# Turning the gates four rounds, and taking the second product two units, behind the first products

**Profile.** How to read it: one execution, slowest core, us unless ns; L and a number is a source line. 1 busy time by engine, 2 the same in 40 slices (tenths; PEclk the granted TensorE clock), 3 DMA queues, 4 the chain that set the end, 5 groups by cost and what they waited for, 6 DMA issues and landing times.

```text
span 3422.1 us, 56840 instructions
## 1 busy us (share of the span) xinstructions
PE 2832.9 (83%) x20625; PEld 1578.7 (46%) x20625; DVE 1910.4 (56%) x3756; ACT 1786.7 (52%) x2707; POOL 1190.6 (35%) x1528
## 2 busy tenths in 40 slices
PE   6858998888888898888888888888888888888724
PEld 3434544544445444445445454444544444444412
DVE  3326664655656564655656564655656564756222
ACT  1123665556565555555565565555565555555513
POOL 2171141432516161433416161523416160505151
PEclk9777998899999898999899999988999899998857
DMA  6325423332424223333323323333324224331112
GB/s 169 113 68 107 75 45 91 65 110 60 114 50 109 58 67 99 66 100 65 106 49 95 72 67 101 69 97 64 108 50 110 57 61 104 64 84 46 59 33 78
DMA packets 379500, 274.18 MB, mean 80 GB/s; under 512 B 211712, under 2 KB 359376, under 8 KB 379232
## 3 DMA queue, kind: packets, MB, share of 16 engines
q1 hardware_dynamic: 331934, 214.55, 26.3%
q0 software_dynamic: 46400, 55.54, 6.3%
q10 hardware_dynamic: 898, 0.47, 0.1%
HBM read 154.42 MB, written 114.74 MB: 79 GB/s over the span
## 4 chain that ended last, share of the span: by engine, by line
PE 53%; DVE 16%; issue 12%; ACT 7%; POOL 7%; DMA 3%; SPq 1%; DVEq 0%; POOLq 0%; ACTq 0%
PE ps L1484 48%; DVE negm L1234 5%; ACT big L1021 3%; DVE hh L1389 3%; PE ps L1779 2%; POOL parts L795 2%; DVE gg L1402 2%; DVE ga L1400 1%; PE ps L1748 1%; DVE hh L1391 1%; POOL xs_scratch L787 1%; PE ps L1571 1%; ACT xTs L1037 1%; DMA h_scratch<-h0t 1%; DVE hh L1392 1%
## 5 line engine op out<-in xcount | busy, mean ns | idle before, releaser
L1234 DVE TENSOR_REDUCE negm<-ps 125x1 f32<-125x750 f32 x1152 | 1071.8, 935 | 892.5 <-PE ps L1484 887.6
L1021 ACT ACTIVATE big<-ps 125x750 f32<-125x750 f32 x1152 | 911.2, 793 | 414.0 <-PE ps L1484 410.0
L1484 PE MATMUL ps<-ks,qs 96*125 96x375 bf16 x2304 | 620.5, 354 | 85.6 <-issue 33.9
L1484 PE MATMUL ps<-qs,ks 99*125 99x375 bf16 x2304 | 626.7, 355 | 21.5 <-DVE negm L1234 16.8
L1484 PE MATMUL ps<-big,V 125*32 125x188 f32 (+1 forms) x9216 | 622.6, 348 | 0.1
L1043 ACT ACTIVATE h1s<-ps,wsc 128x768 f32<-128x768 f32 (+2 forms) x208 | 182.3, 876 | 512.0 <-PE ps L1484 512.0
L689 POOL TENSOR_TENSOR h0t<-h0t,onrm 125x384 f32<-125x384 f32 x48 | 48.2, 1004 | 1021.6 <-DVE onrm L1265 1021.6
L1484 PEld LDWEIGHTS ps<-ks,qs 96*125 96x125 bf16 x2304 | 291.5, 146 | 239.1 <-issue 87.8
L1484 PEld LDWEIGHTS ps<-qs,ks 99*125 99x125 bf16 x2304 | 256.7, 141 | 310.5 <-issue 218.6
L795 POOL DMA_INDIRECT parts<-ys_scratch,dest x192 | 239.9, 1250 | 305.5 <-DMA ys_scratch<-parts 251.7
L1484 PEld LDWEIGHTS ps<-big,V 125*32 125x32 f32 x9216 | 191.9, 111 | 328.0 <-issue 307.5
(11 more groups left out here) (225 smaller groups left out, 3856.7 us busy)
## 6 DMA issues: line engine op xcount, KB each, us to landing
hx<-xs_scratch SPq DMA_DIRECT2D x48, 768.0 KB, 4.9
ys_scratch<-parts SPq DMA_DIRECT2D x144, 192.0 KB, 1.9
qs<-qk_scratch SPq DMA_DIRECT2D x288, 93.8 KB, 3.6
ks<-qk_scratch SPq DMA_DIRECT2D x288, 93.8 KB, 4.3
qk_scratch<-parts SPq DMA_DIRECT2D x32, 562.5 KB, 8.6
h_scratch<-h0t SPq DMA_DIRECT2D x16, 562.5 KB
hn<-h_scratch SPq DMA_DIRECT2D x16, 562.5 KB
h0t<-h_scratch SPq DMA_DIRECT2D x16, 562.5 KB
```

The lines of the kernel that those rows point to most:

```text
L1021: nc.scalar.activation(halves(probs[:, i % 2, h, :]), slot(s, TP), ACT.Exp).then_inc(exp_done, 1)
L1234: V_.tensor_reduce(negm[:, n:n + 1], slot(s, TP), axis=AX.XY, op=MAX, negate=True).then_inc(max_done, 1)
L1484: return nc.tensor.matmul(o, l, r, start=start, stop=stop)
```

**Timings so far.**

| | before |
|---|---|
| median of 3 runs | 3431.79 us (3423.55 to 3432.41) |
| profiled execution | 3423.9 us, span 3422.1 us |
| TensorE busy | 2832.9 us (83%), granted clock 0.895 of full speed |
| VectorE busy | 1910.4 us (56%) |
| ScalarE busy | 1786.7 us (52%) |
| GpSimd busy | 1190.6 us (35%) |
| chain that ended last | PE 53%, DVE 16%, issue 12%, ACT 7%, POOL 7%, DMA 3% |

**Reference program.**

```python
h = tok(x)                                   # window, DFT, mel, log, DCT, projection: (16, 750, 192)
h = h + attn(layernorm(h))                   # 12 heads of 16, softmax over 750 frames
n = layernorm(h)
w, idx = gate(n, gate_w, gate_b)             # softmax, best 2 of 4 groups, best 2 of 8 experts
def expert(x, W1, B1, W3, B3, W2, B2):       # for each expert, and the shared one
    g = swiglu((x @ W1 + B1) * (x @ W3 + B3))  # min/clip at 7, xg * sigmoid(1.702 xg) * (xl + 1)
    return g @ W2 + B2
h = h + sum_k w[k] * expert_idx[k](n) + shared(n)
```

**Patch.** In the middle of the list G stands four rounds behind its H instead of two, and the second product in X is that of the unit two back instead of one back. The last tiles of a batch's units in section 0 move from round 11 to round 13, those of the shared units in section 1 from round 4 to round 6. The order of stores and loads in the queue of SyncE follows. The list of the last batch (`routed`) stood so already and is not changed.

```diff
--- before.py
+++ after.py
@@ -81,24 +81,27 @@
     if section == 2 and routed:
         put(after, 3, ("X", SH, None, -1))
         for r in range(7):
-            unit(5 + 3 * r, SH + r, SH + r + 1, SH + r - 1 if r > 0 else None, -1)
-            if r < 6:
-                put(after, 7 + 3 * r, ("G", SH + r, -1))
+            unit(5 + 3 * r, SH + r, SH + r + 1, SH + r - 2 if r > 1 else None, -1)
+            if r < 5:
+                put(after, 9 + 3 * r, ("G", SH + r, -1))
     if section == 0 and routed:
-        put(after, 1, ("G", SH + 6, -2))
+        put(after, 0, ("G", SH + 5, -2))
         for r in range(7, 10):
-            unit(3 * r - 19, SH + r, SH + r + 1 if r < 9 else None, SH + r - 1, -2)
-            put(after, 3 * r - 17, ("G", SH + r, -2))
-        put(after, 11, ("X", None, U - 1, -2))
+            unit(3 * r - 19, SH + r, SH + r + 1 if r < 9 else None, SH + r - 2, -2)
+            put(after, 3 * r - 18, ("G", SH + r - 1, -2))
+        put(after, 10, ("X", None, U - 2, -2))
+        put(after, 11, ("G", U - 1, -2))
+        put(after, 13, ("X", None, U - 1, -2))
     if section == 0 and shared:
         unit(19, 0, None, None, -1)
-        put(after, 21, ("G", 0, -1))
-        unit(22, 1, None, 0, -1)
+        unit(22, 1, None, None, -1)
+        put(after, 23, ("G", 0, -1))
     if section == 1 and shared:
-        put(after, 0, ("G", 1, -1))
-        unit(1, 2, None, 1, -1)
-        put(after, 3, ("G", 2, -1))
-        put(after, 4, ("X", None, 2, -1))
+        unit(1, 2, None, 0, -1)
+        put(after, 2, ("G", 1, -1))
+        put(after, 3, ("X", None, 1, -1))
+        put(after, 4, ("G", 2, -1))
+        put(after, 6, ("X", None, 2, -1))
     return inside, after
 
 
@@ -126,9 +129,10 @@
 
 
     d = -2
-    rest = [[("G", SH + 6, d), ("H", SH + 7, d), ("X", SH + 8, SH + 6, d)],
-            [("G", SH + 7, d), ("H", SH + 8, d), ("X", SH + 9, SH + 7, d)],
-            [("G", SH + 8, d), ("H", SH + 9, d), ("X", None, SH + 8, d), ("G", SH + 9, d), ("X", None, SH + 9, d)]]
+    rest = [[("G", SH + 5, d), ("H", SH + 7, d), ("X", SH + 8, SH + 5, d)],
+            [("G", SH + 6, d), ("H", SH + 8, d), ("X", SH + 9, SH + 6, d)],
+            [("G", SH + 7, d), ("H", SH + 9, d), ("X", None, SH + 7, d), ("G", SH + 8, d), ("X", None, SH + 8, d),
+             ("G", SH + 9, d), ("X", None, SH + 9, d)]]
     d = -1
     prep = [("F", 0), ("F", 1), ("F", 2), ("H", 0, d), ("F", 3), ("H", 1, d), ("G", 0, d), ("X", None, 0, d), ("H", 2, d),
             ("G", 1, d), ("X", None, 1, d), ("G", 2, d), ("X", None, 2, d)]
@@ -568,7 +572,7 @@
                 if b >= 1:
                     load_stacks(b, 2)
                 if b >= 2:
-                    for r in range(6, 9):
+                    for r in range(5, 9):
                         store_rows(b - 2, r)
                 if b >= 1:
                     load_hA(b)
@@ -590,17 +594,16 @@
                 if b + 1 < B:
                     load_stacks(b + 1, 1)
                 if b >= 1:
+                    load_rows_rest(b - 1, 2)
                     store_rows(b - 1, 0)
-                    load_rows_rest(b - 1, 2)
+                    load_rows_rest(b - 1, 3)
                     store_rows(b - 1, 1)
-                    load_rows_rest(b - 1, 3)
                     store_rows(b - 1, 2)
-                    store_rows(b - 1, 3)
                 if b + 1 < B:
                     load_maxrows(b + 1, 0)
                 if b >= 1:
+                    store_rows(b - 1, 3)
                     store_rows(b - 1, 4)
-                    store_rows(b - 1, 5)
 
             load_hP(1)
             load_hA(0)
@@ -616,7 +619,7 @@
             store_v(1)
             for b in range(B):
                 body(b)
-            for r in range(6, 10):
+            for r in range(5, 10):
                 store_rows(B - 2, r)
             load_rows(B - 1)
             load_rows_rest(B - 1, 2)
```

**Estimate beforehand.** TensorE was taken to set the pace, idled chiefly by the turn of the gates. The sum was 3432 - 256 + 60 + 45 - 30 = about 3250 us, 8 in 10 between 3185 and 3335.

**Outcome.** The kernel now needs 7.3% less time.

The changed kernel takes 3171.56 us (median of 4 runs, 3168.11 to 3190.32) where the kernel before takes 3427.67 us beside it: a ratio of 0.9273 between the means, interval 0.9221 to 0.9325, or about 256 us between the medians.

The account below looks back on a forecast made before the run.

Parts of the forecast that it names:

- What bounds the kernel: Kernel body: TensorE sets the pace, and what idles it is above all the turn of a unit's gates.
- The net loss of idling: TensorE at the turn: up to 256 us of waits removed, about 60 and about 45 us returning elsewhere.
- slot waits: TensorE waiting for slots that VectorE or ScalarE reads late: 0.3 us for each of 208 units, about 60 us.
- What came back: Costs set against the removed waits: about 60 us at slots read late, about 45 us from the later gather.
- The later gather: GpSimd's gather, waiting for a store two rounds later, overruns its slack by about 3 us in 14 batches, about 45 us.
- The slack: GpSimd, from routing's end at 1635.14 to the placement product's read by 1639.98: under 4 us.
- The clock: TensorE's granted clock: fewer stalls should raise it from 0.895, an estimate of 30 us gained.
- The strongest way to be slower: Gate waits return in full as slot waits, later gather costs 5 us in 14 batches: about 3500 us; slower 0.05.

**Why the prediction was right in direction and too timid in size.**

**The main cause.** The change takes away TensorE's waits at the turn of the gates (223.8 us for VectorE's gate product in the body before, 3.8 us in the whole trace after; the body is the trace from 460 us to 173 us before its end), and these waits had cost the clock as well as their own time. Of the 249 us by which the body shrank, 141 us is idling (374 to 232 us) and 108 us is the same products run at a granted clock of 0.96 instead of 0.92 (busy 2415 to 2308 us). With the turn alone moved later, by under a round, and the second product left in its place, the kernel took 3243.9 us; with the second product alone moved it took 3424.3 us, 0.9998 of the kernel before.

**What bounds the kernel: right.** The prediction took TensorE as the pace setter and the turn's wait as its chief idling. With waits of about 1.1 us put back at the turns of the changed kernel, its waits there rose from 33 to 194 us; TensorE idled for 106 us more, the other waits giving way by the rest, and the body became 105 us longer.

**The net loss of idling: close, in part by luck.** The prediction took off 256 us of waits at the turn and gave back about 60 us as slot waits and 45 us at the placement product, 151 us net. The measured fall is 141 us. But all waits at the turn together fell from 256 to 33 us, by 223 and not by 256, and some 36 us came off smaller waits that the prediction had not counted (18.3 us of it at slots that ScalarE copies into parts).

**What came back: about the size forecast, the gather at another place.** The later gather was priced at 45 us, as waits of the placement product for GpSimd. That wait rose from 1.0 to 9.8 us only. The rest came through VectorE, which in the body after waits 13 times for the gathered rows (27.7 us, never before): its next reading of scores stands behind their sum, and TensorE waits for that slot, 42.1 us in 13 waits of over 2 us. Together that is about 51 us. The slack was to shrink by 6.5 us in a batch; in the batch looked at, the time between routing's end and placement fell from 4.8 to 1.2 us, and TensorE had stood still for 3.59 us for the gathered rows shortly before. Of the remaining waits for slots and for the turned gates, those that rose did so by some 58 us, for which the prediction had 60.

**The clock: the term that failed.** The prediction said that fewer stalls would raise the granted clock from 0.895 and are worth an estimate of 30 us, for which it gave no working. The worth was 108 us; these 78 us more put the time below the forecast range. The direction is borne out by two runs. With the waits before filled by products of no use and the turn left in its place, the clock of the body rose to 0.97, TensorE's own work took 135 us less, and the kernel took 3336.81 us, 0.9757 of the kernel before, with 158 us of added products. With long waits of another kind put into the changed kernel (1.92 us on average, for ScalarE), the clock fell from 0.96 to 0.87 and the kernel took 3645.04 us. With shorter ones (1.10 us) the clock stayed at 0.96 and the kernel took 3276.98 us: there the idling cost its own time alone.

The timeline before shows the event: first products of 0.33 us, a wait of 1.64 us at the turn (which starts at 1702.44), and behind it the same products at 0.53 us.

```profile
1695.67 0.33 PE L1484 MATMUL ps<-wAl,xTs 128*128 x1
...
1705.04 0.53 PE L1484 MATMUL ps<-wAl,xTs 128*128 x1
```

The view by windows gives the granted clock of the two stretches, 1.00 and 0.52:

```profile
1695.35:1698.90 3.55, 3.55 (x32) 2.38 (x30) 0.67 (x1) 2.54 (x4) 0.00 (x0) 1.00 0.44 57
1702.44:1709.00 6.56, 6.55 (x33) 3.58 (x34) 0.94 (x1) 1.54 (x3) 6.05 (x7) 0.52 0.32 105
```

Of the clock's two levels (1.2 and 2.4 GHz), TensorE was on the lower one after the wait. Over all runs the body's clock goes with the number of long waits at the turn, and better than with the sum of idling (339 us of it at 0.96 with short waits put back, 275 us at 0.95 with the turn alone moved). Waits of 1.2 us or more (a line drawn for the count alone) are 101 in the kernel before and 92 with the second product alone moved, both at 0.92; 19 with the waits filled, at 0.97; 10 with the turn alone moved, at 0.95; 4 in the changed kernel and 5 with the shorter waits put back, both at 0.96; and 192 with the longer ones, at 0.87. The Trainium skill, "TensorE: Matmul & The Clock Gate", section "A second HAM failure mode: psum-queue depth-cycling", tells of a kernel in which frequent small idling between groups of matmuls makes the clock swing between its levels, and throughput pays for it; the traces agree where the waits are long, with 0.92 (1.53 us on average) and 0.87 (1.92 us), and not where they are shorter, with 0.96 (1.10 us).

**The strongest way to be slower** was that all the turn's waits come back as slot waits while the later gather costs 5 us in each of 14 batches. The waits did not come back: of 223 us some 58 did. The gather's cost did come, about 51 us in all against 70 in that case.

What stays open: why one wait lowers the clock and the next of like length does not. With the waits at the turn of the changed kernel lengthened to 1.92 us on average, one of 1.81 us was followed by first products of 0.33 us and the next, of 1.92 us, by such of 0.53 us.

**What to carry to other kernels.**

In a list that TensorE takes in order, let a product that depends on a chain through other engines stand as many rounds behind as the buffers and the next consumer allow: the work in between has to be there anyway. Price a wait of TensorE with the clock as well: read the granted clock and the duration of the same product ahead of the wait and behind it, since here 108 us of slower products went with 256 us of waits. And look at the length of single waits, not at their sum alone. Where a wait is named after the engine that reads a slot, look at what that engine waited for: here it was a gather that the change had made later.

**What was unexpected of the hardware.**

Two kernels with nearly the same idling of TensorE in the body, 374 us before and 339 us with waits of 1.10 us put back at the turn of the changed kernel, ran at 0.92 and 0.96, and their busy times were 2415 and 2307 us. Going from 1.10 to 1.92 us for such a wait cost 117 us of idling and 234 us of clock: the clock cost twice what the waiting did. And work of no use, 158 us of it, put where TensorE had waited at the turn, made the body 77 us shorter at a clock of 0.97 instead of 0.92.
